# Graph layers on one core: gate copy issued by SyncE, pairs evicted two at a time, carry columns made once

**Profile.** How to read it: one execution, slowest core, us unless ns; L and a number is a source line. 1 busy time by engine, 2 the same in 40 slices (tenths; PEclk the granted TensorE clock), 3 DMA queues, 4 the chain that set the end, 5 groups by cost and what they waited for, 6 DMA issues and landing times.

```text
span 12542.4 us, 313216 instructions
## 1 busy us (share of the span) xinstructions
PE 9263.1 (74%) x91622; PEld 6560.9 (52%) x91622; DVE 7132.8 (57%) x31691; ACT 4949.8 (39%) x11416; POOL 8663.9 (69%) x8537
## 2 busy tenths in 40 slices
PE   0788888808888888888888875777767777577776
PEld 0566666603444444444444443666656666466666
DVE  4677777703998888888888886222222222422222
ACT  0444444400888888788888884000000000100000
POOL 1677777710677777777777775777767777377776
PEclk9999999955999999999999998888888888688888
DMA  6332222296655555555555556999989999499998
GB/s 171 99 87 83 86 86 85 86 61 89 221 212 202 212 207 207 204 210 208 205 207 206 211 203 235 302 310 308 307 276 309 306 303 311 135 310 308 305 306 267
DMA packets 1594602, 2647.99 MB, mean 211 GB/s; under 512 B 482034, under 2 KB 1308015, under 8 KB 1576751
## 3 DMA queue, kind: packets, MB, share of 16 engines
q1 hardware_dynamic: 1015891, 2280.18, 52.1%
q0 software_dynamic: 273696, 285.66, 9.0%
q10 hardware_dynamic: 303536, 64.49, 4.7%
HBM read 1714.77 MB, written 952.34 MB: 213 GB/s over the span
## 4 chain that ended last, share of the span: by engine, by line
POOL 45%; issue 18%; ACT 9%; PE 7%; DMA 7%; ACTq 6%; DVE 5%; SPq 1%; POOLq 1%; DVEq 0%
POOL rows L579 44%; ACT wide L679 7%; DMA rows<-table,idx_now 6%; ACTq L773 3%; PE bank L875 2%; ACT rows L662 2%; PE bank L817 1%; ACTq L669 1%; PE bank L854 1%; ACTq L672 1%; PE bank L844 1%; DVE hot L1182 1%; DVE hot L1183 1%; DVE hot L1181 1%; DMA wide<-agg 1%
## 5 line engine op out<-in xcount | busy, mean ns | idle before, releaser
L579 POOL DMA_INDIRECT rows<-table,idx_now x8425 | 8568.8, 1017 | 3372.6 <-issue 3185.3
L854 PE MATMUL bank<-wide,hs 128*64 128x128 f32 (+1 forms) x57624 | 3597.2, 279 | 325.9 <-DMA wide<-a_dram 216.1
L875 PE MATMUL bank<-hot 128*128 128x392 f32 x8192 | 3074.2, 514 | 879.0 <-ACT wide L679 723.5
L854 PEld LDWEIGHTS bank<-wide,hs 128*64 128x64 f32 x57624 | 3168.5, 150 | 711.1 <-issue 410.8
L679 ACT COPY wide<-bank 128x392 f32<-128x392 f32 x4096 | 2882.8, 871 | 9.5 <-PE bank L875 9.2
L1153 DVE COPY idx_now<-idx_all 128x5 int32 (+1 forms) x1685 | 330.4, 196 | 3997.3 <-DMA rows<-table,idx_now 3995.7
L875 PEld LDWEIGHTS bank<-hot 128*128 128x128 f32 x8192 | 1389.0, 191 | 2202.1 <-DVE hot L1183 1236.8
L844 PE MATMUL bank<-rows,pick 128*64 128x64 f32 (+1 forms) x16850 | 1396.9, 233 | 1136.2 <-DMA rows<-table,idx_now 1134.4
L844 PEld LDWEIGHTS bank<-rows,pick 128*64 128x64 f32 x16850 | 1192.3, 145 | 1662.4 <-issue 1325.7
L668 ACT COPY summed<-bank 64x64 f32<-64x64 f32 (+1 forms) x1685 | 375.5, 223 | 3635.4 <-PE bank L848 3428.4
L1183 DVE TENSOR_SCALAR hot<-iota_row,rec 128x196 f32<-128x196 f32 x4096 | 1579.6, 386 | 0.0
(11 more groups left out here) (147 smaller groups left out, 2445.6 us busy)
## 6 DMA issues: line engine op xcount, KB each, us to landing
wide<-a_dram SPq DMA_DIRECT2D x1344, 896.0 KB
a_dram<-wide SPq DMA_DIRECT2D x512, 896.0 KB
a_dram<-wide SPq DMA_DIRECT2D x512, 672.0 KB
rows<-table,idx_now POOLq DMA_INDIRECT x8425
attr<-in_edge_attr SPq DMA_DIRECT2D x103, 1024.0 KB
table<-wide SPq DMA_DIRECT2D x49, 512.0 KB, 3.2
agg<-summed ACTq DMA_DIRECT2D x1060, 16.0 KB
table<-hs SPq DMA_DIRECT2D x4, 3136.0 KB, 8.8
```

The source lines that it names most:

```text
L579: pool.indirect_dma_start(out=rows[:, slot, k, 0:D], out_offset=None, in_=table[h], in_offset=bass.IndirectOffsetOnAxis(ap=idx_now[:, slot ...
L854: return nc.tensor.matmul(d_acc[b][half, 0:cols], hs[:, c, :], block_c, start=(c < 2), stop=(c >= NC - 2))
L875: nc.tensor.matmul(build[j % 4][:, 0:2 * KEYS], hot_f[:, j % RING, 0:P], hot_f[:, j % RING, P:P + 2 * KEYS], start=True, stop=True).then_i ...
```

**Old kernel.**

- median of three runs: 12620.73 us
- the profiled execution, its span: 12544.2 us, 12542.4 us
- busy in the span: PE, DVE, ACT, POOL: 9263.1, 7132.8, 4949.8, 8663.9 us
- POOL busy, 7800 to 12542 us (hops 2 to 4): 3359.89 us in 3558 instructions
- POOL busy, 3150 to 7800 us (hop 1): 3557.32 us in 3150 instructions
- granted TensorE clock, 2500 to 2900 and 2900 to 3150 us: 0.53, 0.52
- eviction of a 128x392 bank in hop 0 (L687, four adjacent words written): 488 ns, mean of 1632
- `carry` column on VectorE (L1139); `gcn_w` copy on VectorE (L1142, 3600 to 7600 us): 196 ns; 173 ns
- VectorE in hop 1: L1181, L1182, L1183 (a pair's three one-hots): 292, 378, 386 ns

**Task.**

```python
h = relu(layernorm(x))                       # before each layer
x = x + segment_sum(h[src], dst)                                             # hop 0
proj = einsum('ni,rio->nro', h, weight)                                      # 8 edge types
x = x + segment_sum((proj[src, etype] + h_bias) * attention, dst) + h @ loop_weight    # hop 1
norm = dinv[row] * w * dinv[col]             # deg = segment_sum(w, col), with self loops
for _ in range(2):
    y = segment_sum(norm[:, None] * y[row], col)                             # hops 2 and 3
x = x + elu(y @ W.T + b)
pa = sigmoid(edge_attr @ ps_w.T)             # one gate per edge
x = x + segment_sum(pa * (h * cj)[src], dst) * ci                            # hop 4
```

**Modification.** The gate copy `gate_nat` to `gate_d` leaves ScalarE: in place of five large DMAs after hop 0, SyncE issues one for 10 or 15 groups in each loop step of hop 1. SyncE also issues the three copies into `by_start` at the start, `w_nat` first. In hop 1 ScalarE evicts two pairs (two banks) with two copies, one for each kind of weight, so that four adjacent words are written instead of two. The comparison that made a `carry` column for each group runs once over all columns; ScalarE copies a column for each group, and in hop 1 the edge weights into the rows' last column, both until now made by VectorE. TensorE waits for the carry copy through a new semaphore.

```diff
--- before.py
+++ after.py
@@ -121,7 +121,7 @@
         weight = sb("weight", [P, G * K])
         gcn_w = sb("gcn_w", [P, G * K])
         base = sb("base", [P, G + 1])
-        carry_at = sb("carry_at", [P, G])
+        carry_at = sb("carry_at", [P, G + 1])
         base_i = sb("base_i", [1, G], i32)
 
         idx_now = sb("idx_now", [P, U * K], i32)
@@ -187,7 +187,8 @@
         grow = hot[:, 3 * P:3 * P + D + 1]
         merged = hot[:, 4 * P:4 * P + D + 1]
 
-        bank = [ctx.enter_context(nc.psum_tensor(f"bank{b}", [P, 512], f32)) for b in range(8)]
+        psum = ctx.enter_context(nc.psum_tensor("bank", [P, 8, 512], f32))
+        bank = [psum[:, b, :] for b in range(8)]
         acc = bank[0:2]
         build = bank[2:6]
         d_acc = bank[4:6]
@@ -242,6 +243,7 @@
 
         pick_ready = sem("pick_ready")
         group_done = sem("group_done")
+        carry_ready = sem("carry_ready")
         evacuated = sem("evacuated")
         stored = sem("stored")
         agg_in = sem("agg_in")
@@ -397,12 +399,22 @@
                     sp.dma_start(to[bass.ds(i * k + n, 1), q, :, :].rearrange("a r e -> (a r) e"),
                                  gate_sb[32 * q:32 * q + 2, :]).then_inc(gate_stored, 16)
 
+            def lay_gates(i, g, n):
+
+                sp.dma_start(gate_d[:, bass.ds(i * (g * K) + n * K, g * K)].rearrange("p (g k) -> p g k", k=K),
+                             gate_nat[bass.ds(i * (g * GE) + n * GE, g * GE)].rearrange("(g p k) -> p g k", p=P, k=K)
+                             ).then_inc(gate_laid, 16)
+
             def general_hop(h):
                 q = general[h]
                 n = h - q.first
                 if h == 0:
                     with sp.Fori(0, GSTEPS) as i:
                         gate_part(i, 1, 0)
+                if h == 1:
+                    with sp.Fori(0, IT) as i:
+                        lay_gates(i, U, 0)
+                    sp.wait_ge(gate_laid, 16 * IT)
                 sp.wait_ge(q.zeroed, n + 1)
                 sp.dma_start(agg[h][0:NN, :].rearrange("(p c) f -> p (c f)", p=P),
                              wide[:, 0:NC * width[h]]).then_inc(q.zeros, 16)
@@ -421,6 +433,10 @@
             sp.dma_start(row_nat.rearrange("(p j) -> p j", p=NATP), nat_hi).then_inc(nat_stored, 16)
             sp.dma_start(key_nat.rearrange("(p j) -> p j", p=NATP), nat[0]).then_inc(nat_stored, 16)
             sp.wait_ge(pads_stored, 16 * HOPS)
+            sp.dma_start(by_start[:, 2, :], overlapping(w_nat)).then_inc(starts_copied, 16)
+            sp.wait_ge(nat_stored, 32)
+            for field, of in enumerate((key_nat, row_nat)):
+                sp.dma_start(by_start[:, field, :], overlapping(of)).then_inc(starts_copied, 16)
             fast = None
             stores = 0
             for h in range(HOPS):
@@ -484,6 +500,8 @@
                         load_records(h, 1, 1)
                         for n, g, k, g0, k0 in phases(h):
                             with sp.Fori(0, n) as i:
+                                if h == 1:
+                                    lay_gates(i, g, g0)
                                 for b in range(k):
                                     done = BUILT_BEFORE[h] + QUADS * (k0 + b + 1)
                                     if h == 0:
@@ -507,6 +525,7 @@
                         if h == 1:
                             for b in range(2):
                                 sp.wait_ge(a_stored[b], 32 * 2 * BLOCKS + 64)
+                            sp.wait_ge(gate_laid, 16 * sum(n for n, g, k, g0, k0 in phases(1)))
 
                     sp.wait_ge(idx_ready, BEFORE[h] + U * h + GROUPS[h] + U)
                     sp.wait_ge(stored, 16 * (BEFORE[h] + GROUPS[h] + 1))
@@ -530,7 +549,6 @@
                     sp.dma_start(idx_all[:, 0:G * K], src).then_inc(edge_in, 16)
                     sp.dma_start(weight[:, :], edge_w).then_inc(edge_in, 16)
                 elif h == 3:
-                    sp.wait_ge(gate_laid, 16 * 5)
                     sp.dma_start(weight[:, :], gate_d).then_inc(edge_in, 16)
             sp.wait_ge(rows_ready, stores + 1)
             for of, to in node_parts(xs_flat, out):
@@ -657,10 +675,15 @@
 
             def scale(i, g, n, slot):
                 act.wait_ge(gathered[slot], slot_rows(1, i, g, n))
+                nc.scalar.copy(rows[:, slot, :, D], gcn_w[:, bass.ds(i * (g * K) + n * K, K)])
                 for k in range(K):
                     row = rows[:, slot, k, 0:D]
                     last = nc.scalar.mul(row, row, weight[:, bass.ds(i * (g * K) + (n * K + k), 1)])
                 last.then_inc(scaled, 1)
+
+            def carry_in(h, i, g, n, slot):
+
+                nc.scalar.copy(carry[:, slot, 0:1], carry_at[0:WIN, bass.ds(i * g + (FIRST[h] + n), 1)]).then_inc(carry_ready, 1)
 
             def evacuate(h, i, g, n, s):
                 slot = s % U
@@ -671,13 +694,16 @@
                 act.wait_ge(evacuated, i * g + (BEFORE[h] + n + 2))
                 act.dma_start(agg[h][bass.ds(start, WIN), :], summed[:, slot, 0:width[h]]).then_inc(stored, 16)
 
-            def keep_pair(i, k, n, j):
-
-                if j == 0:
+            def keep_pairs(i, k, n, j):
+
+                if j == 1:
                     act.wait_ge(a_stored[n % 2], i * (32 * k) + 64 * (n // 2 + 1))
                 act.wait_ge(built, i * (QUADS * k) + (BUILT_BEFORE[1] + QUADS * n + j + 1 + PRE_BUILT))
-                nc.scalar.copy(a_half[:, n % 2, :, :, 2 * j:2 * j + 2].rearrange("p w c t -> p w t c"),
-                               build[j % 4][:, 0:4 * NC].rearrange("p (w t c) -> p w t c", w=KINDS, t=2)).then_inc(a_there, 1)
+                two = psum[:, 2 + (j - 1) % 4:4 + (j - 1) % 4, 0:4 * NC].rearrange("p b (w t c) -> p w c b t", w=KINDS, t=2)
+                for w in range(KINDS):
+                    last = nc.scalar.copy(a_half[:, n % 2, w, :, 2 * j - 2:2 * j + 2].rearrange("p c (b t) -> p c b t", t=2),
+                                          two[:, w])
+                last.then_inc(a_there, 2)
 
             def keep_quad(i, k, n, j):
 
@@ -710,9 +736,6 @@
                     act.wait_ge(q.sum, t + ((h - q.first) * TILES + 1))
                     nc.scalar.copy(merged[:, 0:width[h]], bank[1][:, 0:width[h]]).then_inc(q.merged, 1)
 
-            act.wait_ge(nat_stored, 32)
-            for field, of in enumerate((key_nat, row_nat, w_nat)):
-                act.dma_start(by_start[:, field, :], overlapping(of)).then_inc(starts_copied, 16)
             layernorm()
             fast = None
             for h in range(HOPS):
@@ -729,6 +752,7 @@
                         nc.scalar.copy(rec_gate[:, 4 * j:4 * j + 4, :].rearrange("p j e -> p (j e)"), build[2 + j % 2][:, :]
                                        ).then_inc(gate_back, 1)
                 with act.If(fast == 1):
+                    carry_in(h, 0, G, 0, 0)
                     if h == 1:
                         act.wait_ge(rec_stored, GATE_RECS)
                         scale(0, G, 0, 0)
@@ -746,7 +770,8 @@
                                     for q in share(s, g, QUADS * k):
                                         b, j = q // QUADS, q % QUADS
                                         if h == 1:
-                                            keep_pair(i, k, k0 + b, j)
+                                            if j % 2 == 1:
+                                                keep_pairs(i, k, k0 + b, j)
                                             continue
                                         if j == QUADS - 1:
                                             out_of_sum(h, i, k, k0 + b, b % 2, BN)
@@ -756,6 +781,7 @@
                                         if j == QUADS // 2:
                                             gates(i, k, k0 + b)
                                 evacuate(h, i, g, g0 + s, s)
+                                carry_in(h, i, g, g0 + s + 1, (s + 1) % U)
                                 if h == 1 and (n > 1 or g0 + s + 1 < G):
                                     scale(i, g, g0 + s + 1, (s + 1) % U)
                             if h in STREAM:
@@ -767,11 +793,6 @@
                     general_hop(h)
 
                 if h == 0:
-                    act.wait_ge(gate_stored, 64 * (GSTEPS + 1))
-                    for u in range(5):
-                        part = slice(u * G // 5 * GE, (u + 1) * G // 5 * GE)
-                        act.dma_start(gate_d[:, u * G // 5 * K:(u + 1) * G // 5 * K].rearrange("p (g k) -> p g k", k=K),
-                                      gate_nat[part].rearrange("(g p k) -> p g k", p=P, k=K)).then_inc(gate_laid, 16)
                     layernorm()
                     stages(True)
                 elif h == 1:
@@ -843,6 +864,7 @@
                 for k in range(K):
                     nc.tensor.matmul(acc[s % 2][0:WIN, 0:W], pick[:, n % 2, k, :], rows[:, slot, k, 0:W],
                                      start=(k == 0), stop=False)
+                pe.wait_ge(carry_ready, i * g + (BEFORE[h] + h + n + 1))
```

(6 more changed lines are left out.)

**Forecast.** The prediction named three bounds: ScalarE's gate copies before the first layer norm, its start copies, and GpSimd's gathers in hop 1. It summed 310 + 40 + 40 - 30 = 360 us saved, for 12,260 us, from 12,020 to 12,370.

**After the run.** The kernel now needs 2.2% more time.

| | before | after |
|---|---|---|
| median, four runs each | 12606.06 us | 12887.91 us |
| span of the profiled execution | 12542.4 us | 12875.8 us |
| first gather of hop 1 (GpSimd, start) | 3126.82 us | 2783.56 us |
| table store of hop 2 (SyncE, start) | 7736.82 us | 8069.92 us |
| from that store to the end | 4805.6 us | 4805.9 us |

The change makes the kernel slower: ratio 1.0223, 95% interval 1.021 to 1.0236. By the traces, hop 1 starts 343 us earlier and lasts 676 us longer (5286.4 us against 4610.0 us from its first gather to the next table store); what follows is the same. The two sum to the 333 us by which the spans differ. The profiled execution of the kernel before took 12544.2 us, 62 us less than the median above, so the medians differ by only 282 us; which stretch the other 50 us belong to is not known.

What follows compares the result with a forecast made beforehand.

Steps and rivals of the forecast that it cites:

- taking the gate copies off the chain: Between hop 0 and the first layer norm: ScalarE's gate copy issue no longer delays the norm's square, saving 300 to 316 us.
- the start copies: At the kernel's start: SyncE issues them in place of ScalarE, which spent about 60 us on them, saving 30 to 50 us.
- GpSimd sets the pace in hop 1: Hop 1: gathers without a pause, 1.128 us each and 0.30 us between, fill 7.15 us of a group's 7.2 us.
- The evictions' relief: Hop 1, ScalarE: runs of four words should free 1.5 us a group, less 0.4 us for two copies gained.
- The gain of 20 to 60 us in hop 1: Hop 1, from 4,500 us: VectorE loses about 0.35 us a group, if GpSimd's longer gathers come from VectorE working beside them.
- Perhaps 30 us: Hop 1: cost of the 62 small gate copies loading the DMA queues, set against the gains.
- The prediction's way to a slower end: Hop 1: 20-byte gate copy pieces delay gathers and block stores over 0.7 us a group, 450 us, for 12,710 us; slower 0.04.

**Why the prediction was wrong.**

The forecast was 12,260 us and faster; measured were 12,888 us, 2.2% slower than before. In what follows, a step is one of the 60 passes through hop 1's long loop, ten groups each: 71.4 us before, 82.4 us after.

**The main cause was not in the sum at all: where ScalarE's loop lies in its code.** The added and removed instructions moved the long loop of hop 1 to a place where part of its code is loaded again at each of its turns. At the turn ScalarE does nothing for 5.3 us, below called the hole, and a packet of the queue that loads instructions lands in it every time, 1.2 us before ScalarE goes on. TensorE runs out of banks meanwhile and comes back at a granted clock of 0.60, against 1.00 before. With the gate copies out of hop 1, a step takes 82.6 us with the code where the change put it and 75.1 us with the code 50 instructions further on: 7.5 us, 450 us over the loop. The same 50 idle instructions ahead of the loops, put into the kernel before, made that one 2.5% slower, with the same hole. The length of the loop alone doesn't tell: 331 instructions had the hole, 353 had none. The code came in packets of 8,192 bytes; at which places the loop is loaded again wasn't seen.

**That taking the gate copies off the chain saves 300 to 316 us, and the start copies 30 to 50 us, was nearly right.** VectorE's wait for ScalarE's square after hop 0 fell from 265 to 5.5 us, 260 us less, and the start was 29 us shorter. Hop 1 began 343 us earlier, within the 330 to 366 us that the two make, but only with 55 us won in hop 0 and around the projection, which the sum didn't have.

**"GpSimd sets the pace in hop 1" was the step that failed by reasoning.** It was read from gathers without a pause, each lengthened to 1.128 us. In one run the code was moved, the gate copy put back on ScalarE and the pairs shared out in twos, which leaves in hop 1 the cheaper evictions and the moved copies. There the gathers took 0.958 us, GpSimd waited 489 us of 3,800 for TensorE (before 33 us of 4,000), and the step was 71.8 us, as before (71.4). So the busy row without gaps was no proof of a limit: its gathers got shorter when other work changed, and the speed didn't. By the waits of that run, what holds the step is the round between ScalarE and TensorE: TensorE fills four banks and stops (659 us); ScalarE evicts the sum, issues its store, copies and scales the next rows, and only then frees a bank. That is argued, not shown: no run changed this round alone, and VectorE, idle for 424 us of the 3,800, may be close behind it. The evictions' relief was larger than forecast, 6.4 of them a group at 387 ns less each, 2.5 us and not 1.5, and in this run it bought ScalarE 561 us of waiting for TensorE, not speed. The gain of 20 to 60 us in hop 1 wasn't there.

**Double evictions have a price of their own, not counted.** The change hands two banks back at once. Where a group ends on half of such a double eviction, a bank stays held, TensorE gets three pairs ahead instead of four, waits 2.5 us, and continues at a clock of 0.66. With the pairs shared out so that no group ends on a half, a step was 3.3 us shorter (75.1 to 71.8 us, without the hole and the gate copies), 200 us over the loop.

**"Perhaps 30 us" for the gate copies in hop 1 was too small by nine times.** With the hole gone, they cost 4.5 us a step, 271 us (79.6 us with them, 75.1 without), by holding up the store of a group's sum that ScalarE waits for. In the change as it was this doesn't show, because the copy goes out while ScalarE stands in the hole: taking out the gate copies alone left the step at 82.6 us. Taking away the hole alone brought the step only from 82.4 to 79.6 us, and the kernel was still 0.7% slower than before. The prediction's way to a slower end was that the gate copies hold up gathers and block stores, 450 us; they hold something up, but it is the stores of the sums, and in the change as it was the hole covers it.

Sum of hop 1's loop: 7.5 us (code, measured without the gate copies) + 3.3 us (split) + 0 (gate copies, hidden) + 0.4 us (all else, 71.8 - 71.4) = 11.2 us a step, measured 11.0. How much of the 7.5 us is put down to the code depends on the order: with the gate copies in, it is 2.8 us, and the other 4.5 us stay as theirs. The 60 steps and the hop's two short phases make the 676 us that outweigh the 343 us won.

**What to carry to other kernels.**

An edit that adds or removes instructions anywhere ahead of a large loop can move that loop in its engine's code and cost more than the edit is worth. Look for an "issue" wait once a step at the loop's first line, for a packet of the instruction queue inside it and for a doubled count of such packets, and try a few dozen idle instructions ahead of the loop before judging the edit itself. Where two engines hand four buffers to and fro, a cheaper step on one of them need not buy anything (here 387 ns less for each eviction bought nothing), and handing back two buffers at once can leave the other engine with fewer to work ahead in. Work moved off the chain into a busy loop is to be priced there with the other stalls removed, or one stall hides the other.

**What was not expected of the hardware.**

- The reload of code at the turn of ScalarE's loop: 5.3 us of idle ScalarE with a code packet landing in it, twice the code packets (5 to 10 a step), decided by place and not by length alone (331 instructions with, 353 without; 50 idle instructions ahead of the loop made it come or go).
- One gate copy of 25.6 KB (10 groups x 128 x 5 words of 4 bytes) in pieces of 20 bytes, issued in 0.7 us, held up the store of a group's sum so that ScalarE stood 3.88 us for it, and about as long once a step (46 such waits, 170 us in 4,000).
- Evicting with four adjacent words written took 484 ns for 392 elements, against 871 ns written with the long dimension innermost, one word every 128 bytes. The Trainium skill's "SBUF — State Buffer", section "Door 1: The DMA port swizzle (why `[64,N]` ≈ `[32,N]`)", says that consecutive accesses to one 16-byte line, four words of this type, run at full bandwidth and that each access crossing to a new line pays. The two durations agree with it; no run separates the order of writing from the order of reading, which changed too.
- GpSimd's indirect gathers took 1.128 us in hop 1 before and 0.956 us after, with the same data. They took 1.13 us in both other runs of the kernel before and 0.954 to 0.960 us in all runs of the changed one, also with the weights' copy back on VectorE. What lengthens them wasn't tried.
